# Turning two chunks of x before the modulation vector is there, with the projections reordered

**Profile.** How to read it: one execution, slowest core, us unless ns; L and a number is a source line. 1 busy time by engine, 2 the same in 40 slices (tenths; PEclk the granted TensorE clock), 3 DMA queues, 4 the chain that set the end, 5 groups by cost and what they waited for, 6 DMA issues and landing times.

```text
span 1571.8 us, 29369 instructions; the slowest of 8 cores (1556.5 to 1571.8 us)
## 1 busy us (share of the span) xinstructions
PE 1398.9 (89%) x9702; PEld 955.1 (61%) x9702; DVE 1111.8 (71%) x1794; ACT 1022.5 (65%) x1322; POOL 379.9 (24%) x341
## 2 busy tenths in 40 slices
PE   0489899999999999999757996999999999999997
PEld 0354344434453354433346785888898888988886
DVE  5667787788766656678767776768686777777561
ACT  2348777787778877888925578756657474755451
POOL 7210000001256765541214452101010000101011
PEclk9689999999999999999979997999999999999998
DMA  8926655655254644456534544506042230405043
GB/s 275 294 65 198 201 162 183 212 208 204 97 165 155 174 161 148 148 163 221 186 111 128 169 144 149 168 2 188 2 121 69 65 125 27 163 2 162 2 146 110
DMA packets 88371, 222.82 MB, mean 142 GB/s; under 512 B 8480, under 2 KB 37408, under 8 KB 88224
## 3 DMA queue, kind: packets, MB, share of 16 engines
q1 hardware_dynamic: 86208, 214.60, 42.7%
q0 software_dynamic: 1728, 6.29, 2.3%
q10 hardware_dynamic: 288, 0.07, 0.0%
HBM read 206.24 MB, written 20.97 MB: 145 GB/s over the span
## 4 chain that ended last, share of the span: by engine, by line
PE 67%; DVE 13%; issue 6%; ACT 4%; DMA 4%; SPq 3%; POOL 3%; DVEq 0%; POOLq 0%; ACTq 0%
PE psS L710 13%; PE psS L719 13%; PE psV L740 12%; PE psV L636 10%; PE psS L620 9%; PE psP L583 3%; PE psP L599 3%; DVE Dt L1065 1%; DVE Dt L1071 1%; SPq L1496 1%; POOL stg L1421 1%; DMA stg<-wg 1%; SPq L1501 1%; DMA xin<-x 1%; ACT PT L929 1%
## 5 line engine op out<-in xcount | busy, mean ns | idle before, releaser
L929 ACT ACTIVATE PT<-psS 128x1024 bf16<-128x1024 f32 x512 | 508.1, 1027 | 145.5 <-PE psS L620 139.3
L620 PE MATMUL psS<-Qz,Kz 128*128 128x512 bf16 x1024 | 309.5, 385 | 28.6 <-ACT PT L929 21.3
L636 PE MATMUL psV<-PT,Vt 128*128 128x512 bf16 x1024 | 286.6, 382 | 16.4 <-DVE Rt L1075 16.2
L719 PE MATMUL psS<-hq,tu 128*128 128x256 bf16 x2048 | 249.0, 276 | 19.7 <-DVE gup L1268 19.7
L710 PE MATMUL psS<-hq,tg 128*128 128x256 bf16 x2048 | 248.5, 275 | 9.2 <-DVE hq L1169 9.2
L740 PE MATMUL psV<-gq,dt 128*128 128x256 bf16 x2048 | 235.2, 276 | 17.3 <-DMA dt<-td 12.4
L719 PEld LDWEIGHTS psS<-hq,tu 128*128 128x128 fp8e4 x2048 | 201.8, 99 | 46.7 <-issue 21.8
L740 PEld LDWEIGHTS psV<-gq,dt 128*128 128x128 fp8e4 x2048 | 202.5, 99 | 44.7 <-issue 19.4
L710 PEld LDWEIGHTS psS<-hq,tg 128*128 128x128 fp8e4 x2048 | 202.5, 99 | 35.2 <-issue 9.9
L620 PEld LDWEIGHTS psS<-Qz,Kz 128*128 128x128 bf16 x1024 | 92.3, 98 | 167.4 <-issue 96.8
L636 PEld LDWEIGHTS psV<-PT,Vt 128*128 128x128 bf16 x1024 | 99.4, 98 | 143.2 <-issue 28.8
(11 more groups left out here) (143 smaller groups left out, 1570.7 us busy)
## 6 DMA issues: line engine op xcount, KB each, us to landing
stg<-wg SPq DMA_DIRECT2D x64, 512.0 KB, 5.7
stg<-wu SPq DMA_DIRECT2D x64, 512.0 KB, 4.9
stg<-wd SPq DMA_DIRECT2D x64, 512.0 KB, 4.7
dt<-td SPq DMA_DIRECT2D x64, 512.0 KB, 4.6
wm<-wmodT SPq DMA_DIRECT2D x48, 512.0 KB, 9.2
xin<-x SPq DMA_DIRECT2D x16, 512.0 KB, 16.3
xr<-xT SPq DMA_DIRECT2D x32, 256.0 KB, 3.4
x2d<-xr SPq DMA_DIRECT2D x32, 256.0 KB, 2.0
```

The lines of the kernel that those rows point to most:

```text
L620: ins = te.matmul(bankS(2 * b + hd), Kz[c % 2][hd][:, kt * 128:(kt + 1) * 128], Qz[g % 3][hd], start=True, stop=True)
L636: ins = te.matmul((psA, psD)[hd], Vt[c % 3][:, vo:vo + 128], PT[a % NPT][:, hd * 512:(hd + 1) * 512], start=(kt == 0), stop=(kt == 15))
L719: ins = te.matmul(bankS(2 + b)[:, o_ * 256:(o_ + 1) * 256], tu[:, w:w + 128], hq[g % 2][:, db * 256:(db + 1) * 256], start=(db == 0), stop ...
L929: se.activation(PT[s % NPT], psS[:, (s % 2) * 1024:(s % 2 + 1) * 1024], AF.Exp, scale=0.125).then_inc(act_exp, 1)
```

**Starting point.**

| what | value |
|---|---|
| median of 3 runs | 1571.77 us (1569.33 to 1573.93) |
| profiled execution: time; span of its slowest core, core 5 | 1573.53 us; 1571.8 us |
| spans of all cores | 1556.5 to 1571.8 us |
| busy PE, DVE, ACT, POOL | 89%, 71%, 65%, 24% |
| mean granted TensorE clock, core 5 | 0.964 |
| chain that ended last, by engine | PE 67%, DVE 13%, ACT 4%, DMA 4%, SPq 3%, POOL 3% |

**Computes.**

```python
mod = (silu(c) @ wmod).reshape(8, 6, 1, 1024)
sa, ca, ga, sb, cb, gb = (mod[:, i] for i in range(6))
ga = (2 * (ga >= 0) - 1) * maximum(abs(ga), 0.25)      # gb likewise
h = layernorm(x) * (1 + ca) + sa
x = x + ga * attention(h, W_qkv)                       # 16 heads of 64, softmax over 2048 keys
h = layernorm(x) * (1 + cb) + sb
x = x + gb * ffn(h)     # silu(bitlinear(h, gate)) * bitlinear(h, up), then bitlinear(., down)
# bitlinear: activations rounded to 8 bits by token, weights to -1, 0, 1
```

**Change tried.** Chunks 0 and 1 are turned as soon as they are normalized: ScalarE evicts them unmodulated as f32 into `xz`, and VectorE modulates them into `hA` once `avec` is there. ScalarE normalizes chunks 0 and 1 whole and half of chunk 3. The x tiles of chunk 1 are loaded ahead of the sixteen wmod tiles, and those of chunks 2 and 3 wait for nothing. The projections before the attention are reordered, and two of later use (K of pair 1, chunk 0; Q of pair 0, chunk 1) with their sums are done with them. ScalarE evicts the V of this part; all of chunk 3's turning is ScalarE's too.

```diff
+HEAD = ([("qk", 0, 1, 0), ("v", 0, 0, 0), ("nm", 0, 1, 0), ("qk", 0, 0, 0), ("v", 0, 1, 0),
+         ("nm", 0, 0, 0)],
+        [("qk", 0, 1, 1), ("v", 0, 2, 0), ("nm", 0, 1, 1), ("v", 0, 3, 0)],
+        [("qk", 0, 1, 2), ("v", 0, 4, 0), ("nm", 0, 1, 2), ("v", 0, 5, 0)],
+        [("qk", 0, 1, 3), ("v", 0, 6, 0), ("nm", 0, 1, 3), ("v", 0, 7, 0), ("qk", 1, 1, 0),
+         ("qk", 0, 0, 1), ("nm", 1, 1, 0), ("nm", 0, 0, 1)])
...
+            todo = [t for t in todo if ("qk",) + t not in self.jid]
...
+    xz = [at("xz%d" % n, o + 16 * n, [128, 4096], F32) for n in range(2)]
...
         turn(0)
-        pe.wait_ge(act_turn, 8)
+        turn(1)
+        pe.wait_ge(d_const2, 48)
+        pe.wait_ge(h_done, 8)
         for piece in plan.proj[("P", 0)]:
             proj(*piece)
-        turn(1)
-        turn(2)
-        pe.wait_ge(act_turn, 16)
-        pe.wait_ge(d_const2, 48)
+        pe.wait_ge(h_done, 16)
         for piece in plan.proj[("P", 1)]:
             proj(*piece)
-        turn(3)
+        turn(2)
         pe.wait_ge(act_turn, 24)
         for piece in plan.proj[("P", 2)]:
             proj(*piece)
-        pe.wait_ge(act_turn, 29)
-        pe.wait_ge(turn_v, 3)
+        turn(3)
+        pe.wait_ge(act_turn, 32)
         for piece in plan.proj[("P", 3)]:
             proj(*piece)
...
         def turned(n):
-            for db in ON_ACT[n]:
+            for db in range(8):
                 act.wait_ge(pe_turn, 8 * n + db + 1)
-                act.wait_ge(avec_done, 1)
-                se.activation(hA[:, db * T + n * 512:db * T + (n + 1) * 512], bankS(db % 4),
-                              AF.Identity, scale=avec[:, db:db + 1],
-                              bias=modv[:, db:db + 1]).then_inc(act_turn, 1)
+                if n < 2:
+                    se.activation(zT(n, db), bankS(db % 4).rearrange("p (i t) -> p i t", i=4),
+                                  AF.Identity).then_inc(act_turn, 1)
+                else:
+                    act.wait_ge(avec_done, 1)
+                    se.activation(hA[:, db * T + n * 512:db * T + (n + 1) * 512], bankS(db % 4),
+                                  AF.Identity, scale=avec[:, db:db + 1],
+                                  bias=modv[:, db:db + 1]).then_inc(act_turn, 1)
...
-        spread_out(0)
...
-        turned(0)
-        spread_out(1)
+        for n in range(2):
+            spread_out(n)
+            normalized(n, range(4))
+            turned(n)
         spread_out(2)
-        squared(("P", 0))
-        turned(1)
+        values(("P", 0))
+        values(("P", 1))
         spread_out(3)
         turned(2)
-        squared(("P", 1))
+        normalized(3, (2, 3))
+        values(("P", 2))
         turned(3)
-        squared(("P", 2))
-        squared(("P", 3))
+        values(("P", 3))
...
+        def modulate(n):
+            for db in range(8):
+                dve.wait_ge(act_turn, 8 * n + db + 1)
+                dve.wait_ge(avec_done, 1)
+                ve.tensor_scalar(hA[:, db * T + n * 512:db * T + (n + 1) * 512].rearrange(
+                    "p (i t) -> p i t", i=4), zT(n, db), avec[:, db:db + 1], modv[:, db:db + 1],
+                    ALU.mult, ALU.add).then_inc(h_done, 1)
...
         stats(0)
+        stats(1)
         for k in range(16):
             mod_dot(k)
         dve.wait_ge(mod_done, 16)
         ve.tensor_scalar(avec, modv[:, 8:16], 1.0, None, ALU.add).then_inc(avec_done, 1)
-        stats(1)
+        modulate(0)
+        modulate(1)
         stats(2)
-        taken_out(("P", 0))
+        heads_out(("P", 0))
+        heads_out(("P", 1))
         stats(3)
-        taken_out(("P", 1))
...
-        taken_out(("P", 2))
-        taken_out(("P", 3))
+        heads_out(("P", 2))
+        heads_out(("P", 3))
...
-        for t in range(4):
+        for t in range(8):
             x_load(t)
         for k in range(16):
             mod_load(k)
-        for t in range(4, 8):
-            x_load(t)
         for dst, src in ((onesb, onesb_d), (bswap, bswap_d), (onesf, onesf_d)):
             sy.dma_start(out=dst, in_=src).then_inc(d_const2, 16)
-        sp.wait_ge(d_wm[12], 16)
         for t in range(8, 16):
             x_load(t)
```

**After the run.** New time over old: 1.0042, so close to no change.

The changed kernel takes 1579.38 us (median of 11 runs) where the kernel before takes 1571.95 (11 runs beside it). The ratio is 1.0042, with a 95% interval of 1.0024 to 1.0059: 4 to 9 us slower. The ratio leaves out two runs of the changed kernel and one of the kernel before, in which the cores of one die ran at a lower granted clock; without them the medians are 1577.43 and 1571.86 us, and the means 1578.4 and 1571.9 us, 6.5 us apart. The profiled execution took 1580.69 us and its slowest core, core 7 this time, spans 1579.1 us. One core's span scatters by some 20 us over the chip, so I also use means over the eight cores of a profiled run.

The account below looks back on a forecast made before the run. Until the first score at 108.57 us, loads and then chains between engines bound the kernel; from 120 us TensorE is busy. A first score 9 us later, less 4.5 us won, gives +4.5 on 1571.8: 1576 us, range 1566 to 1585.

Parts of the forecast that it names:

- three outcomes: Whole kernel: chance 0.22 of faster by over 0.3%, 0.36 of within 0.3%, 0.42 of slower by over 0.3%.
- The load order makes the vector 6.5 us later: Loads at the start: four more x tiles, 2.1 MB, ahead of the modulation weights bring the vector near 57 us.
- Sixteen modulations take 10 to 13 us: VectorE behind the vector: sixteen modulations of 0.60 to 0.80 us each, only then chunk 2's statistics, 6 us.
- The projections stop at the fourth bank until about 75 us: Before the attention: VectorE, busy modulating and with statistics, evicts no Q or K, so projections stop until about 75 us.
- Chunk 3's statistics from 82 to 88 us: Before the attention: statistics follow the evictions, near 82 to 88 us; ScalarE takes them before evicting the turned chunk 2.
- Chunk 2 ready near 94, chunk 3 near 107, first score 9 us late: Before the attention: after these chunks the last projections end near 117 us; first score about 9 us later than 108.57.
- 4 to 4.6 us come back in the first attention group: First attention group: two projections and two row sums, 4.6 us of TensorE, leave it; ScalarE's exponentials bound it soon after.
- TensorE is full in the attention: Attention from 120 us: TensorE is busy 19.57 of 20 us, so projection work taken out is time won.
- The sum, +9 - 4.5 = +4.5 us: Whole kernel: first score about 9 us later, less 4.5 us from the first attention group, on 1571.8, or 1576 us.
- The way to "not slower": Whole kernel about 1567 us if the vector stays near 51 us and modulations take 8 us; later steps gain about 9.

**Why the prediction was right in direction and range.**

The forecast was 1576 us, 1566 to 1585, with slower by over 0.3% the likeliest of three outcomes at 0.42; the kernel took 1579.4, 7.4 us more than before by the medians and 6.5 by the means of the runs compared, where 4.5 were forecast.

The main cause of the loss is that the modulation vector is formed 7.2 us later (56.0 instead of 48.8 us, mean of the cores) and that the new order behind it makes up for none of this: from the vector to the first score it takes 61.1 us instead of 58.5, so that the first score comes 9.9 us later. In the changed kernel this stretch hardly depends on when the vector comes. The vector comes between 53.6 and 57.5 us over the eight cores, and the stretch is 60.5 to 61.6 us on each. With 2.1 MB fewer loads the vector came 1.6 us and the first score 1.1 us sooner.

The vector is late for two reasons that overlap. The new load order alone, put into the kernel before, made it 7.3 us later; 4.2 us of this reached the first score, and the kernel took 1576.88 us, ratio 1.0016 (0.9998 to 1.0034), not clear of the noise. And VectorE now takes the statistics of chunk 1 ahead of its sixteen dot products, which begin at 32.3 instead of 19.0 us; they are 1.34 us apart, and with 2.1 MB fewer loads the vector still came at 54.4 us, 5.6 us later than before. How the loss divides between the two stays open, since the changed kernel was not run with either of them undone whole.

The longer stretch behind the vector is mostly a matter of order. TensorE begins to turn chunk 2 at 81.9 us instead of 71.2, 3.5 us further behind the vector, because it now takes the projections of chunks 0 and 1 ahead of it. ScalarE then begins to evict 5.6 us behind the beginning of the turning instead of 4.0, because it takes chunk 3's root first and that waits for VectorE's statistics. About 2.5 us come back behind this eviction. Twice in this stretch eight projection matmuls ran at a lower granted clock behind a stall (3.11 and 3.08 us), where they took 1.89 us in the kernel before; what that cost at the first score was not isolated. Of these terms only ScalarE's wait was changed on the chip: with the eviction of chunk 2 put ahead of it the first score came at 113.6 instead of 117.1 us, and the kernel took 1575.05 us, ratio 1.0001 to the kernel before of that round (0.9983 to 1.0020). That is a remedy and not the cause found: the wait was in the kernel before too, 3.71 us against 4.51.

In the kernel before, TensorE turned chunk 2 from 72.81 us, VectorE had all four chunks' statistics by 76.36 + 0.21 us, and ScalarE, which had waited 3.71 us for them, then evicted chunk 2 (timeline of core 5):

```profile
72.81 2.77 PE L565 MATMUL psS<-ident,xin 128*128 128x128 f32 x16 [1.76 <-POOL xin L1463]
...
76.36 0.21 DVE L991 BATCH_NORM_AGGREGATE bnm<-bns 128x2 f32<-128x12 f32 x1
76.66 0.30 ACT L806 ACTIVATE rstd<-bnm,cst_s 128x4 f32<-128x4 f32 x1 [3.71 <-DVE bnm L991]
76.87 5.46 ACT L813 ACTIVATE hA<-psS,modv,avec 128x512 bf16<-128x512 f32 x8
```

In the changed kernel TensorE turned it from 82.94 us, and the last statistics end at 88.07 + 0.21 us, since VectorE takes them after sixteen modulations and after the evictions of two rounds of projections, for which it must wait on TensorE.

Point by point:

- The load order makes the vector 6.5 us later, from 2.1 MB at 324 GB/s: right (7.2), and so was carrying it whole to the first score, since in the new order nothing hides it; in the old engine order 3 us of it were hidden. What the step left out is that VectorE's own queue holds the vector nearly as long: with 2.1 MB fewer loads it came just 1.6 us sooner.
- Sixteen modulations take 10 to 13 us: mis-sized. They took 7.4 us, one starting every 0.46 us.
- The projections stop at the fourth bank until about 75 us: they did stop, but earlier, at the first sum of squares, and until 71.9 us. The prediction named VectorE as what held the banks; ScalarE, too, stood 27 us before the root of chunk 2 and squared nothing. The stall ended 3 us sooner than forecast and the work behind it took 3 us longer than forecast, until 82.2 us, with eight projection matmuls in 3.11 us instead of 1.89 among it. So the two errors cancel, and the match at 82 us is in part luck.
- Chunk 3's statistics from 82 to 88 us, and ScalarE's eviction of chunk 2 behind them: right (82.2 to 88.3, eviction at 88.58 us), and confirmed by exchanging the two. The prediction did not say that the kernel before has the same wait.
- Chunk 2 ready near 94, chunk 3 near 107, first score 9 us late: right (94.0, 106.0, 9.9).
- 4 to 4.6 us come back in the first attention group: mis-sized. 2.9 us came back (24.9 to 22.0 us from first score to end of the group). In the changed kernel without the extra projections that stretch took 25.3 us on the six cores that kept their clock, so they are worth 3.3. The premise was that TensorE is full in the attention, read from the window from 120 us. The group begins 11 us ahead of that window, and in the first 20 us of it TensorE was busy 17.9 us before and 18.0 after. Also, the matmuls taken out were in part replaced: on the slowest cores the group held 20 projection matmuls before and 8 after, 12 fewer and not 16. Which of the two sets the 2.9 us was not separated.
- The sum, +9 - 4.5 = +4.5 us: with the measured terms it is +9.9 - 2.9 = +7.0 us at the end of the first group, where the times differ by 6.5 to 7.4. The mis-sized term is the second, 2.9 for 4.5; the first was 0.9 short. The means of the cores of the profiled runs end only 4.3 us apart. The difference falls to 5.4 us by the thirteenth of the 32 groups and to 4.9 by the last; with the load order alone in the kernel before it does not fall (4.2 and 5.4 us at the first and the thirteenth). So part of the change helps later groups too; which part stays open.
- The way to "not slower", a vector near 51 us and sixteen modulations in 8 us: the second half held (7.4), the first did not (56.0). That all later steps then move up was left untested.

**What to carry to other kernels.**

When work is moved to an earlier place, follow each engine's program order past it: the engine that was relieved (ScalarE, no longer waiting for the vector) here stood behind the next long wait on its list, 27 us and then 4.5 us, with finished results in PSUM. Put evictions ahead of waits for data that is needed later; here exchanging two calls brought the first score 3.5 us sooner and the kernel back to the time of before within 0.2%. And before loads are brought forward on a full DMA, count what they push back, and ask what else holds the engine behind them: here VectorE's own queue would have held the vector 5.6 us even without them. When two kernels are compared by windows, lay the windows at the same step and not at the same time.

**What the runs showed of the hardware.**

A `tensor_scalar` of 128x512 f32 to bf16 took VectorE 540 ns for one when the source was in SBUF (one starting every 0.46 us, 7.39 us for 16), while the same operation from PSUM took 803 ns for one in the kernel before. The Trainium skill, "VectorE: DVE Perf Modes", section "Mode 2×_2P — use both read ports for one tensor", says that such an operation handles two elements a cycle from SBUF and cannot from PSUM, which has one read port; these two numbers agree in direction, with 1.5 times the duration from PSUM.

After 18.64 us without a matmul, TensorE's first eight projection matmuls took 3.57 us, at the lower of its two levels (1.2 GHz), against 1.89 us at 2.4 GHz; the granted clocks of the two stretches were 0.50 and 1.00. The kernel before had this too, 3.54 us for its first eight behind an idle stretch. After a stall of 4.66 us ahead of the sums at 71.92 us, the next eight took 3.11 us at a granted clock of 0.58.

In the kernel without the extra projections, two cores of a die held a granted clock of 0.81 from 140 to 200 us and 0.93 on average over the next 100. Windows of its core 6 (length, busy us of PE, PEld, DVE, ACT, POOL, clock, DMA share, GB/s):

```profile
120.00:140.00 20.00, 18.23 (x61) 6.85 (x64) 11.31 (x22) 14.39 (x16) 0.69 (x1) 0.71 0.65 175
140.00:160.00 20.00, 19.83 (x76) 7.89 (x75) 15.92 (x19) 15.50 (x17) 1.71 (x3) 0.81 0.55 139
160.00:200.00 40.00, 38.58 (x144) 15.29 (x146) 31.12 (x37) 29.95 (x32) 2.24 (x4) 0.81 0.72 201
200.00:300.00 100.00, 95.86 (x460) 46.50 (x468) 76.11 (x97) 71.70 (x77) 7.20 (x11) 0.93 0.63 171
```

and of its core 5, on the same die:

```profile
120.00:140.00 20.00, 19.98 (x87) 8.60 (x86) 12.07 (x20) 15.15 (x17) 1.37 (x2) 0.93 0.64 188
140.00:160.00 20.00, 19.31 (x89) 8.24 (x88) 16.65 (x19) 17.77 (x20) 1.37 (x2) 1.00 0.64 180
```

The Trainium skill, "TensorE: Matmul & The Clock Gate", Part 1, tells of a peak-current limiter that takes a whole die to 13/16 of the clock, 81.2%, once three of its cores run dense matmuls. The level agrees with the 0.81; the extent does not, since it was two cores of four. One run of the kernel before, 1593.1 us with two cores of a die at 0.945 and 0.954 over the span, looks the same by these numbers, but it was not profiled. Why the kernel without the extra projections met this in most of its runs, and whether the edit has to do with it, stays open.
